# Attention scores and maxima as pairs of 64-partition matmuls, with high and low parts kept once

## The edit

Q and K are kept once for each pair of heads: q_hi, q_lo, k_hi, k_lo with head 0 on partitions 0 to 63 and head 1 on 64 to 127. Every score and every unit is now a pair of matmuls of 64 partitions each, one for each head, into the two banks of a pair of banks. A score takes four such pairs: high x high, high x low, low x high, and ones x shift (shift holds the negated maxima in one row of each half, zeros elsewhere). A unit takes one pair, high x high, 32 units a chunk become 16 pairs, and VectorE reduces both halves in one instruction; outside the prologue there is one buffer for them, mb. ScalarE writes the high part from the bank and VectorE subtracts it from the bank for the low part; the staging buffer and GpSimd's part in it are gone. One unit stands in each step before the desk piece, a second one in some steps after the values.

```diff
-WITHIN_M = {5: "Q1", 11: "V0", 17: "V1", 23: "V2", 29: "V3"}
+WITHIN_M = {2: "Q1", 5: "V0", 8: "V1", 11: "V2", 14: "V3"}
-UNITS = 2 * (TOK // CHUNKS) * len(MPIECES)
+UNITS = (TOK // CHUNKS) * len(MPIECES)
-UNITS_AT = [2, 4, 4, 0, 1, 3, 2, 2, 4, 3, 2, 2, 3]
+UNITS_AT = [1, 1, 1, 1, 2, 1, 2, 1, 2, 1, 1, 1, 1]
-        mring = [mb[:, 0:CHUNK], mb[:, CHUNK:]] + quad
+        mring = [mb, sc[0], sc[1]]
...
 # ScalarE, desk piece of Q or K
-                    nc.scalar.activation(staged[:, 0:w], bank[:, 0:w], ACT.Copy).then_inc(desk_free, 1)
-                    act.wait_ge(desk_free, desk_before(p, name) + 1)
-                    for h in range(2):
-                        for dst, half in ((q_hm, h), (q_hl, 1 - h)) if k == "Q" else ((k_hh, 0), (k_hh, 1)):
-                            last = nc.scalar.activation(dst[to][h][half * D:(half + 1) * D, cols],
-                                                        staged[h * D:(h + 1) * D, 0:w], ACT.Copy)
-                    last.then_inc(hi_ready, 1)
+                    nc.scalar.activation((q_hi if k == "Q" else k_hi)[to][:, c0:c0 + w], bank[:, 0:w], ACT.Copy)\
+                      .then_inc(hi_ready, 1)
...
 # VectorE (GpSimd's split_low is gone)
+            def low_part(p, name, b):
+                ...
+                dve.wait_ge(hi_ready, q * 8 + (PREP.index(name[:2]) + 1))
+                nc.vector.tensor_tensor(lo[to][:, c0:c0 + w], bank[:, 0:w], hi[to][:, c0:c0 + w].bitcast(F32),
+                                        ALU.subtract).then_inc(desk_free, 1)
...
-                nc.vector.tensor_reduce(mx[:, h, j, u:u + 1], bank[:, 0:MPIECES[u][1]], AX.X, ALU.max)\
-                  .then_inc(max_free, 1)
+                nc.vector.tensor_reduce(mx[:, :, j, u], pair[:, :].rearrange("p (h k) -> p h k", h=2)[:, :, 0:MPIECES[u][1]],
+                                        AX.X, ALU.max).then_inc(max_free, 1)
...
 # TensorE, unit_scores
-                mm(bank[:, 0:w], q_hl[b][h][:, j * P:(j + 1) * P], k_hh[b][h][:, k0:k0 + w])\
-                    .then_inc(max_full, 1)
+                for h in range(2):
+                    own = slice(h * D, (h + 1) * D)
+                    last = mm(pair[:, h * CHUNK:h * CHUNK + w], q_hi[b][own, j * P:(j + 1) * P],
+                              k_hi[b][own, k0:k0 + w])
+                last.then_inc(max_full, 1)
...
 # TensorE, scores
-                for h in range(2):
-                    dst = sc[i % 2][0:rows, h * CHUNK:(h + 1) * CHUNK]
-                    deep = D + 1 if h == 0 else P
-                    mm(dst, k_hh[b][h][:, t * P:t * P + rows], q_hl[b][h][:, qs], True, False)
-                    last = mm(dst, k_l1[b][h][0:deep, t * P:t * P + rows], q_hm[b][h][0:deep, qs], False, True)
-                    if h == 0:
-                        between()
+                keys, qs = slice(t * P, t * P + rows), slice(c * CHUNK, (c + 1) * CHUNK)
+                passes = ((k_hi[b][:, keys], q_hi[b][:, qs]), (k_hi[b][:, keys], q_lo[b][:, qs]),
+                          (k_lo[b][:, keys], q_hi[b][:, qs]), (ones_r[:, 0:rows], shift[:, c % 2, :]))
+                for n, (k, q) in enumerate(passes):
+                    for h in range(2):
+                        own = slice(h * D, (h + 1) * D)
+                        last = mm(sc[i % 2][0:rows, h * CHUNK:(h + 1) * CHUNK], k[own], q[own],
+                                  n == 0, n == len(passes) - 1)
                 last.then_inc(sc_full, 1)
...
 # TensorE, one step of a window
-                    scores(p, i, b, between)
-                    for n in units[1:AHEAD[0]]:
+                    scores(p, i, b)
+                    for n in units[:1]:
                         unit_scores(*ahead, n, ub, False)
                     name = desk_order(first, last).get(i)
                     if name:
                         desk_piece(p, name, 1 - b)
-                    for n in units[AHEAD[0]:AHEAD[1]]:
-                        unit_scores(*ahead, n, ub, False)
                     if i:
                         values(p, i - 1, b)
-                    for n in units[AHEAD[1]:]:
+                    for n in units[1:]:
                         unit_scores(*ahead, n, ub, False)
```

More of the change, by code:

```diff
@@ L81 @@
 assert len(LAST) == 4 * CHUNKS - 1 + N_WT
-UNITS_AT = [2, 4, 4, 0, 1, 3, 2, 2, 4, 3, 2, 2, 3]
-UNITS_LAST_AT = [3, 4, 3, 0, 2, 2, 2, 1, 4, 4, 2, 2, 3]
+UNITS_AT = [1, 1, 1, 1, 2, 1, 2, 1, 2, 1, 1, 1, 1]
+UNITS_LAST_AT = [1, 1, 1, 1, 2, 1, 2, 1, 2, 1, 1, 1, 1]
 LEAD = 2
-AHEAD = (2, 6, 2)
 EARLY = sum(UNITS_AT[-LEAD:])
@@ L181, in sb @@
             return att.enter_context(nc.sbuf_tensor(name, shape, dt))
-        q_hl, q_hm, k_hh, k_l1, v_pair = [], [], [], [], []
+        q_hi, q_lo, k_hi, k_lo, v_pair = [], [], [], [], []
         for b in range(2):
[L189 to L192, removed]
+            q_hi.append(sb(f"q_hi{b}", [P, S], F32R))
+            q_lo.append(sb(f"q_lo{b}", [P, S], F32R))
+            k_hi.append(sb(f"k_hi{b}", [P, TE], F32R))
+            k_lo.append(sb(f"k_lo{b}", [P, TE], F32R))
             v_pair.append(sb(f"v_pair{b}", [P, TT, P]))
@@ L200, in gated_block @@
         den_inv = sb("den_inv", [P, BLOCKS])
-        stage = sb("stage", [P, CHUNK])
+        ones_r = sb("ones_r", [P, P], F32R)
+        shift = sb("shift", [P, 2, CHUNK], F32R)
         w_qkv = [sb(f"w_{n}", [P, KT, P]) for n in "qkv"]
@@ L268, in gated_block @@
         desk_full, desk_free = sem("desk_full"), sem("desk_free")
-        hi_ready, lo_ready, zeroed = sem("hi_ready"), sem("lo_ready"), sem("zeroed")
+        hi_ready, zeroed = sem("hi_ready"), sem("zeroed")
         max_full, max_free, nm_ready = sem("max_full"), sem("max_free"), sem("nm_ready")
@@ L331, in prologue_bank, with lo_made @@
             return (desk, ob)[PROLOGUE.index(name) % 2]
-        def prologue_stage(name):
-            return (stage[:, :], o_sb[:, 0, :])[PREP.index(name) % 2]
+        def lo_made(p, name):
+            return desk_before(p, name) + 1
         def result(j):
@@ L364, in load, with send_shift @@
                       .then_inc((wq_in, wk_in, wv_in)[n], 16)
-            def send_shift(p, c, b):
+            def send_shift(p, c):
                 sp.wait_ge(desk_free, desk_before(p, f"T{c}") + 1)
                 for h in range(2):
-                    row = slice(D, D + 1) if h == 0 else slice(0, 1)
-                    sp.dma_start(q_hm[b][h][row, c * CHUNK:(c + 1) * CHUNK].bitcast(F32),
+                    sp.dma_start(shift[h * D:h * D + 1, c % 2, :].bitcast(F32),
                                  nmT[4 * h:4 * h + 4, :].bitcast(F32)).then_inc(shift_in, 16)
@@ L394, in window @@
                 for c in range(1, CHUNKS):
-                    send_shift(p, c, b)
+                    send_shift(p, c)
                 if not last:
-                    send_shift(p, 0, 1 - b)
+                    send_shift(p, 0)
             load("k", 0)
@@ L406, in _ @@
             sp.dma_start(w_o[:, :], wo_v[0]).then_inc(wo_in, 16)
-            send_shift(-1, 0, 0)
+            sp.wait_ge(zeroed, 2)
+            send_shift(-1, 0)
             window(0, 0, first=True)
@@ L433, in _ @@
             pool.wait_ge(consts, 1)
[L435 to L440, removed]
+            nc.gpsimd.memset(ones_r[:, :].bitcast(F32), 1.0).then_inc(zeroed, 1)
+            nc.gpsimd.memset(shift[:, :, :].bitcast(F32), 0.0).then_inc(zeroed, 1)
             def add(p, i):
@@ L458, in add, with window @@
                       .then_inc(add_b, 1)
[L460 to L467, removed]
-                for h in range(2):
[L469 to L477, removed]
+            def window(p):
                 for i in range(STEPS):
                     add(p, i)
[L480 to L491, removed]
+            window(0)
             with pool.Fori(0, PAIRS // 2 - 1) as n:
-                window(1 + 2 * n, 1)
-                window(2 + 2 * n, 0)
-            window(PAIRS - 1, 1, last=True)
+                window(1 + 2 * n)
+                window(2 + 2 * n)
+            window(PAIRS - 1)
             for c in range(CHUNKS):
@@ L533, in desk_piece @@
                     c0, w = (n * CHUNK, CHUNK) if k == "Q" else k_cols(n)
-                    cols = slice(c0, c0 + w)
-                    done = PREP.index(name[:2])
                     act.wait_ge(desk_full, desk_before(p, name) + 1)
[L537 to L543, removed]
-                    nc.scalar.activation(staged[:, 0:w], bank[:, 0:w], ACT.Copy).then_inc(desk_free, 1)
-                    act.wait_ge(desk_free, desk_before(p, name) + 1)
-                    for h in range(2):
-                        for dst, half in ((q_hm, h), (q_hl, 1 - h)) if k == "Q" else ((k_hh, 0), (k_hh, 1)):
-                            last = nc.scalar.activation(dst[to][h][half * D:(half + 1) * D, cols],
-                                                        staged[h * D:(h + 1) * D, 0:w], ACT.Copy)
-                    last.then_inc(hi_ready, 1)
```

(70 more changed lines are left out.)

## The program it belongs to

```python
Q = jnp.einsum('bsm,hmd->bhsd', layernorm(x), Wq)      # K and V the same from ctx_1024
scores = jnp.einsum('bhsd,bhtd->bhst', Q, K) / sqrt(64)
A = jax.nn.softmax(scores, axis=-1)
O = jnp.einsum('bhst,bhtd->bhsd', A, V)
x = x + tanh(g_xattn) * (Ocat @ Wo)
x = x + tanh(g_ffn) * ffn(layernorm(x))                # quantised weights and activations
```

## Where the time went without the edit

| | before |
|---|---|
| median time | 1599.07 us |
| profiled execution, its time / its span | 1600.61 / 1598.8 us |
| PE busy, whole span | 1484.6 us (93%) |
| PE busy from 500 to 1300 us | 788.81 of 800 us |
| DVE / ACT / POOL busy, 500 to 1300 us | 555.39 / 367.66 / 497.30 us |
| granted TensorE clock, 500 to 1300 us | 0.99 |
| the chain of waits | PE 87%, DVE 7%, ACT 2% |
| waits of PE for the maxima (DVE), 300 to 1300 us | 6.1 us |

### One profiled run, no edit

The page is one execution under the profiler, slowest core; times in us unless marked ns, Lnnn a source line. Parts: engine busy times, 40 slices in busy tenths (PEclk is TensorE's granted clock), DMA queues, the critical chain, the costliest instruction groups (busy, mean ns, idle before and its releaser), DMA issues.

```text
span 1598.8 us, 21196 instructions
## 1 busy us (share of the span) xinstructions
PE 1484.6 (93%) x6064; PEld 818.7 (51%) x6064; DVE 1116.1 (70%) x1911; ACT 735.2 (46%) x937; POOL 910.8 (57%) x546
## 2 busy tenths in 40 slices
PE   6999999999999999999999999999999999879329
PEld 4544555455455555455545454554555444457217
DVE  6676667666767666767676576667676888867982
ACT  5455435543554345534554355435543333436640
POOL 4576656665766556656665466657665555511240
PEclk8999999999999999999999999999999999979659
DMA  4000000000000000000000000000000100000001
GB/s 107 11 1 1 1 11 4 1 1 11 4 1 1 5 12 1 1 1 11 4 2 1 12 5 1 1 11 4 1 1 1 43 1 1 0 20 1 0 0 53
DMA packets 24459, 14.02 MB, mean 9 GB/s; under 512 B 13962, under 2 KB 24076, under 8 KB 24332
## 3 DMA queue, kind: packets, MB, share of 16 engines
q1 hardware_dynamic: 24332, 12.53, 2.9%
HBM read 10.29 MB, written 2.10 MB: 8 GB/s over the span
## 4 chain that ended last, share of the span: by engine, by line
PE 87%; DVE 7%; ACT 2%; POOL 1%; issue 1%; DMA 1%; SPq 0%; ACTq 0%; POOLq 0%; DVEq 0%
PE scores L977 33%; PE ob L977 26%; PE desk L977 14%; PE mb L977 13%; DVE mx L719 3%; DVE lanes L857 2%; DVE gate L931 1%; ACT k_hh L548 1%; PE scores L994 0%; DVE up L907 0%; POOL gate L510 0%; POOL gate L512 0%; ACT ints L670 0%; DMA v_pair<-in_ctx 0%; DVE psum_p L741 0%
## 5 line engine op out<-in xcount | busy, mean ns | idle before, releaser
L719 DVE TENSOR_REDUCE mx<-mb 128x1 f32<-128x400 f32 x1000 | 560.2, 572 | 394.2 <-PE mb L977 364.9
L457 POOL TENSOR_TENSOR psum_p<-psum_p,ring 128x768 f32<-128x768 f32 (+1 forms) x352 | 644.6, 1831 | 276.5 <-ACT ring L595 252.0
L595 ACT ACTIVATE ring<-scores 128x1024 f32<-128x1024 f32 (+1 forms) x416 | 424.9, 1022 | 628.4 <-PE scores L977 621.5
L977 PE MATMUL ob<-ring,v_pair 128*64 128x512 f32 (+1 forms) x1664 | 447.8, 618 | 1.0 <-ACT ring L595 1.0
L977 PE MATMUL mb<-k_hh,q_hl 128*128 128x400 f32 x1000 | 375.9, 387 | 12.6 <-DVE mx L719 9.8
L977 PE MATMUL scores<-q_hl,k_hh 128*128 128x512 f32 (+1 forms) x832 | 371.1, 446 | 8.6 <-issue 5.5
L977 PEld LDWEIGHTS scores<-q_hl,k_hh 128*128 128x128 f32 (+1 forms) x832 | 154.6, 186 | 359.2 <-issue 187.9
L977 PE MATMUL scores<-q_hm,k_l 65*128 65x512 f32 (+1 forms) x832 | 330.4, 397 | 0.0
L741 DVE TENSOR_TENSOR psum_p<-psum_p,ring 128x256 f32<-128x256 f32 (+1 forms) x352 | 254.3, 723 | 0.4 <-ACT ring L595 0.3
L977 PEld LDWEIGHTS mb<-k_hh,q_hl 128*128 128x128 f32 x1000 | 187.2, 190 | 113.1 <-DVE mx L719 61.0
L977 PEld LDWEIGHTS scores<-q_hm,k_l 65*128 65x128 f32 (+1 forms) x832 | 155.4, 187 | 3.5
(11 more groups left out here) (154 smaller groups left out, 1128.1 us busy)
## 6 DMA issues: line engine op xcount, KB each, us to landing
xacc<-in_x SPq DMA_DIRECT2D x4, 512.0 KB, 6.6
out<-xacc SPq DMA_DIRECT2D x4, 512.0 KB, 3.1
v_pair<-in_ctx SPq DMA_DIRECT2D x2, 768.0 KB
w_k<-in_L_xattn_Wk SPq DMA_DIRECT2D x16, 64.0 KB, 2.0
w_q<-in_L_xattn_Wq SPq DMA_DIRECT2D x16, 64.0 KB, 2.1
w_v<-in_L_xattn_Wv SPq DMA_DIRECT2D x16, 64.0 KB, 2.1
w_o<-in_L_xattn_Wo SPq DMA_DIRECT2D x8, 128.0 KB, 2.1
q_hm<-nmT SPq DMA_DIRECT2D x64, 2.0 KB
```

What stands on the lines that cost most here:

```text
L457: nc.gpsimd.tensor_tensor(acc, acc, ring[0:rows, i % RING, SPLIT:], ALU.add)\
L595: nc.scalar.activation(ring[0:rows, i % RING, :], sc[i % 2][0:rows, :], ACT.Exp, scale=SCALE)\
L719: nc.vector.tensor_reduce(mx[:, h, j, u:u + 1], bank[:, 0:MPIECES[u][1]], AX.X, ALU.max)\
L977: return nc.tensor.matmul(out_, lhsT, rhs, start=start, stop=stop)
```

## Measured

Run time went up by 1.1%.

The changed kernel takes 1616.93 us (median of 4 runs, 1615.34 to 1618.95) against 1598.76 us for the kernel before: a ratio of 1.0108, with a 95% interval from 1.0091 to 1.0125. It is slower by 18 us, or 1.1%, where I had forecast 45 us faster.

A forecast was written before the change was run, and what follows sets the result against it. TensorE was taken to bound the kernel, so its slots were counted: +33, -80, +20, +8 and -8 us, sum -27 us. As some costs might be absent, the likeliest was put at -45 us: 1554 us, range 1500 to 1640 us.

The forecast's parts named there:

- The two halves of a pair run side by side: Attention scores on TensorE: four pairs of 64-partition matmuls were to take about the four slots a step had before.
- The extra 0.02 us a pair: Score matmuls on TensorE: each slot perhaps 0.02 us longer, +33 us over 416 steps.
- 512 units fewer: Maxima on TensorE: 512 pairs in place of 1024 units, saving 66 to 92 us, say 80.
- The margin that I gave for the other case: Pairs on TensorE: 0.07 us more for each pair was said to use up the gain already.
- halves one after the other: Score steps on TensorE: four slots more each, +383 us, for about 1970 us; slower overall had chance 0.25.
- Switches between 64-partition scores and 128-partition desk work cost 0.11 us each, 20 us in all.: TensorE, between 64-row scores and 128-row desk work: another 0.11 us about 180 times, +20 us.
- VectorE gets lighter, and may hold TensorE back by 8 us.: Maxima reductions on VectorE: 1000 fall to 500 at 0.99 us; the one pair buffer may delay TensorE, +8 us.
- The change of order moves nothing in the sum.: Order within the attention steps, with values in every step: no effect on the sum.
- GpSimd's savings lie off the path.: GpSimd's work, like ScalarE's: its savings were taken to lie off the path, with no term in the sum.
- The prologue gets 8 us shorter.: Prologue: staged copies and subtractions before its first units and some wait in its reductions go, -8 us.
- The strongest way to the other side: Pairs on TensorE: halves running one after the other, or nearly, +383 us; slower overall had chance 0.25.

## Review

### Why the prediction was wrong

I forecast 1554 us, in a range of 1500 to 1640 us, and 1616.9 us was measured: inside the range, but only because it was wide, and on the other side of the 1598.8 us of the kernel before.

**The main cause of the slowdown** is VectorE waiting for GpSimd. Both add the exponentials in every step, VectorE 256 columns and GpSimd 768, all operands in SBUF. An addition of VectorE's that starts while one of GpSimd's runs ends only 0.28 us after it. That happened to 156 of 384 additions before the change and to 280 after it, and after it the wait was nearly GpSimd's whole length: VectorE's addition took 1341 ns in the mean, 723 before, and 0.42 us undisturbed. With GpSimd's addition cut to 8 columns the changed kernel fell from 1616.9 to 1560.5 us, 56 us; the same cut took 6 us from the kernel before. So the collision costs about 50 us more after the change than before it.

- The Trainium skill, "SBUF — State Buffer", section "Who interferes with whom", states that a VectorE instruction with two SBUF inputs contends with a GpSimd instruction that reads SBUF, and says of the port pair that the two share: "it's an exclusive lock". The traces here agree: 1341 against 416 ns, and an end that follows GpSimd's by 0.28 us wherever in GpSimd's addition VectorE's began.

Point by point:

- *The two halves of a pair run side by side.* Right. A pair of 64-partition matmuls holds TensorE for 0.23 us (512 columns) or 0.18 us (400 columns), as one matmul did before. The extra 0.02 us a pair that I added (+33 us) isn't there. 512 units fewer at 0.18 us are 92 us, where I took 80. The margin that I gave for the other case was worked out wrongly: 0.07 us more for each of 1664 pairs is 116 us, where my sum without the +33 us was -60 us; 0.04 us a pair would already have used that up. The time that I gave for halves one after the other doesn't come out of my numbers either: 1599 + 383 us is 1982 us, or 1955 us with the sum of -27 us, not 1970.
- *Switches between 64-partition scores and 128-partition desk work cost 0.11 us each, 20 us in all.* The mechanism was right, the size too small: a desk piece pays twice, going in (from a unit to the desk piece 0.18 us before, 0.27 after) and inside (from the first matmul of the piece to the values behind it, for the output projection 0.95 us before and 1.06 after, for the Q projection 1.81 and 1.91). About 160 such pieces x 0.2 us are 32 us. The Trainium skill, "TensorEngine Tiling (Array Packing)", section "Key Properties", says that a change of tiling mode drains TensorE, without a price; the traces show the price and not what it consists of.
- *VectorE gets lighter, and may hold TensorE back by 8 us.* This step failed. VectorE's own work did get lighter: with the collision cut out of both kernels it was busy for 1008.7 us before and 968.7 us after. But VectorE's additions, which the change doesn't touch, had no term in my sum at all, as if their time couldn't move. In the kernel before they took 723 ns in the mean, with a median of 417 and a maximum of 1790 ns from 500 to 1300 us; that spread was a sign that some of them waited, and that the time depends on when they stand. VectorE's busy time went up by 100 us in 800, not down. With VectorE late, the normalisation behind the addition freed the desk bank late: TensorE waited 31 us for it between 300 and 1300 us, and in the kernel before this wait isn't in the list.
- *"The change of order moves nothing in the sum."* Wrong. With VectorE's addition moved ahead of its reduction, and nothing else, the changed kernel fell from 1616.9 to 1574.2 us.
- *"GpSimd's savings lie off the path."* GpSimd lost 150 us of subtractions (84 and 67 us in the page before); what that alone was worth wasn't tried. But its additions stayed in every step, and they were on the path, through VectorE.
- *The prologue gets 8 us shorter.* Right in its direction, too large: the first score matmul of the attention starts 2 us earlier (51.91 against 54.02 us).
- *The strongest way to the other side was sought in the pairs.* It lay in two engines off the path.

The account of TensorE, by the two kernels with GpSimd's addition cut, from the first to the last score matmul: the matmuls should give -92 us for the units and +32 us for the switches, -60 us, and its busy time fell by 57 us; its idle time rose by 26 us; together -31 us. The medians of the two kernels, 1592.4 and 1560.5 us, lie 32 us apart. The collision adds the 50 us above, which makes +18 us as measured; this last step is no check of its own, since the 50 us were worked out from the same four times.

What of the 26 us of idle time is due to the single buffer for the maxima wasn't tried by itself, since no bank was left for a second pair. The trace with the short GpSimd addition shows TensorE waiting 15.4 us for VectorE's reductions between 300 and 1300 us, against 4.5 us in the kernel before with the same cut, and 5.5 us for the desk bank, a wait that the kernel before hasn't.

Why the additions cost so much more than before is shown by their place. VectorE's addition stands behind the reduction of 0.99 us that the change made, and 272 of 280 meetings are with GpSimd's addition of the next tile, 0.43 us after its start; with VectorE's addition ahead of the reduction, 258 of 264 are with that of the same tile, 1.23 us after its start, and its mean falls from 1341 to 925 ns. How much of this comes from the longer reduction and how much from the units' new places behind the scores wasn't measured apart.

With the additions given to GpSimd alone, and so no collision, the changed kernel does the whole computation in 1561.1 us, 2.3% less than the kernel before.

### What to carry to other kernels

Before the mean time of an instruction goes into a sum, look at its minimum and maximum: where they differ by four times, as here, the mean can hold a wait, and then a change of order elsewhere changes it. Where VectorE and GpSimd both add with two operands in SBUF in each step, take their instructions as one shared resource, and give the work to one of them or set them apart in time. Two 64-partition matmuls on different halves cost one slot, but here a piece of 128-partition matmuls among them paid 0.1 us twice, so keep pieces of one shape together.

### What the runs showed of the hardware

- A pair of float32r matmuls with 64 partitions each, on partitions 0 to 63 and 64 to 127 and into two banks, starts every 0.23 us with 512 columns, with two weight loads for each pair; the loads don't show.
- A VectorE addition with both operands in SBUF that starts during such an addition on GpSimd ends 0.28 us after it with 256 columns (median of 280; 0.28 to 0.33 us), and 0.02 to 0.03 us after it with 8 (254 cases), whether it began early or late in it. The time of waiting is counted as busy time of the waiting instruction.
- The other way round GpSimd waits: in the changed kernel 58 of its additions took 2.09 to 2.11 us in place of 1.83, when VectorE's of 0.42 us had begun just before. In the lines below VectorE was first by 0.01 us:

```profile
625.63 0.99 DVE L693 TENSOR_REDUCE mx<-mb 128x2 f32<-128x800 f32 x1
626.53 0.42 DVE L715 TENSOR_TENSOR psum_p<-psum_p,ring 128x256 f32<-128x256 f32 x1
626.54 2.09 POOL L452 TENSOR_TENSOR psum_p<-psum_p,ring 128x768 f32<-128x768 f32 x1 [1.99 <-ACT ring L551]
```

- An operation with one operand in PSUM isn't part of this: o_sb<-desk,o_sb ran from 617.88 for 0.68 us while GpSimd began its addition at 618.16 and took its usual 1.81 us. Nor are the reductions from PSUM: 989, 990 and 992 ns in the runs with and without GpSimd's long addition.
- A passage from 64-partition pairs to 128-partition matmuls cost 0.09 us at the first of them (0.18 us to 0.27 us from a unit to the piece) and 0.10 us between the first and the second (0.43 us to 0.53 us in the Q projection).
